# Negated maxima in one 32x32 square, moved by one transfer, and the loads of each head issued by ScalarE

**Profile.** The page is one execution under the profiler, slowest core; times in us unless marked ns, Lnnn a source line. Parts: engine busy times, 40 slices in busy tenths (PEclk is TensorE's granted clock), DMA queues, the critical chain, the costliest instruction groups (busy, mean ns, idle before and its releaser), DMA issues. The chain is left out here.

```text
span 728.8 us, 15996 instructions; the slowest of 8 cores (714.7 to 728.8 us)
## 1 busy us (share of the span) xinstructions
PE 627.1 (86%) x5727; PEld 354.2 (49%) x5727; DVE 529.5 (73%) x1070; ACT 448.5 (62%) x894; POOL 380.1 (52%) x343
## 2 busy tenths in 40 slices
PE   3734988999996989678999799999999999999984
PEld 2411322333332323245766456666666676666664
DVE  5653756557563745588896789888888888988872
ACT  4501656557563647346677577777777777777771
POOL 5500000112101003297886798888887988888750
PEclk9955999899997989889999999999999999999998
DMA  6633223233262322065330653263463446432220
GB/s 129 173 97 101 48 88 74 74 92 107 81 192 94 88 54 78 9 175 148 88 89 31 194 125 92 67 191 72 112 189 78 118 98 197 99 92 60 74 59 13
DMA packets 56550, 73.55 MB, mean 101 GB/s; under 512 B 11540, under 2 KB 37144, under 8 KB 55692
## 3 DMA queue, kind: packets, MB, share of 16 engines
q1 hardware_dynamic: 55632, 71.69, 36.7%
q10 hardware_dynamic: 840, 0.84, 0.4%
HBM read 54.80 MB, written 17.56 MB: 99 GB/s over the span
## 5 line engine op out<-in xcount | busy, mean ns | idle before, releaser
L1816 ACT ACTIVATE probs<-exp_ps 128x448 f32<-128x448 f32 x256 | 128.7, 545 | 129.0 <-PE exp_ps L1752 93.4
L1828 DVE TENSOR_REDUCE maxima<-max_ps 128x1 f32<-128x1024 f32 x112 | 135.1, 1223 | 95.3 <-PE max_ps L1712 60.8
L989 POOL TENSOR_TENSOR rn<-ss,minus_half 128x8 f32<-128x8 f32 x78 | 130.2, 1679 | 23.4 <-DVE ss L790 21.1
L996 POOL TENSOR_TENSOR t<-t 128x512 f32<-128x512 f32 x78 | 99.5, 1276 | 43.1 <-DVE t L817 42.6
L1750 PE MATMUL exp_ps<-qst,kst 85*128 85x448 bf16 x256 | 81.7, 374 | 29.1 <-DMA qst<-mrow 28.2
L441 PE MATMUL proj_ps<-wqkv,xs 128*128 128x512 f32 x156 | 82.3, 611 | 3.0 <-DVE t L817 2.3
L815 DVE TENSOR_TENSOR t<-proj_ps,rot 128x512 f32<-128x512 f32 x78 | 53.5, 686 | 20.2 <-ACT sq L660 20.2
L1750 PEld LDWEIGHTS exp_ps<-qst,kst 85*128 85x128 bf16 x256 | 21.6, 98 | 91.8 <-ACT probs L1816 53.1
L1765 PE MATMUL acc_ps<-probs,vst 128*9 128x448 f32 x512 | 64.3, 576 | 1.4 <-ACT probs L1816 1.1
L1712 PE MATMUL max_ps<-kmx,qmx 32*128 32x512 bf16 (+1 forms) x256 | 47.6, 421 | 14.9 <-DMA band<-lines 11.1
L696 ACT ACTIVATE kT<-turn_ps 64x512 f32<-64x512 f32 x80 | 47.4, 593 | 13.6 <-PE turn_ps L458 10.8
(11 more groups left out here) (209 smaller groups left out, 1217.2 us busy)
## 6 DMA issues: line engine op xcount, KB each, us to landing
vw<-v_rows SPq DMA_DIRECT2D x38, 512.0 KB, 6.4
v_rows<-vals SPq DMA_DIRECT2D x40, 256.0 KB, 2.0
wqkv<-in_L_ffn_Wqkv SPq DMA_DIRECT2D x6, 1536.0 KB, 8.7
band<-lines SPq DMA_DIRECT2D x16, 288.0 KB
kst<-k_rows SPq DMA_DIRECT2D x16, 288.0 KB
ctx_rows<-y SPq DMA_DIRECT2D x14, 224.0 KB
wo_l<-in_L_ffn_Wo SPq DMA_DIRECT2D x6, 512.0 KB, 10.1
k_rows<-parts_k SPq DMA_DIRECT2D x8, 256.0 KB
```

The lines of the kernel that those rows point to most:

```text
L989: pool.tensor_tensor(rn[:, c, :], ss[:, c, :], minus_half[:, 0:HC], ALU.pow)\
L996: pool.tensor_tensor(t1[:, c, :], t1[:, c, :], t2[:, c, :], ALU.add).then_inc(C["rot_summed"][c], 1)
L1816: act.activation(probs[step % PROBS][:, :], exp_ps[:, step % RING, 0:FRAME], ACT.Exp)\
L1828: dve.tensor_reduce(maxima[:, h % 2, qt, half:half + 1], max_ps[j % 2][:, :, :], AX.XY, ALU.max)\
```

**Timings so far.**

- time, median of 3 runs: 728.94 us (723.86 to 756.63)
- the profiled execution: 730.61 us; span of its slowest core 728.8 us
- spans of the 8 cores: 714.7 to 728.8 us
- TensorE (PE) busy: 627.1 us, 86%
- VectorE (DVE) busy: 529.5 us, 73%
- ScalarE (ACT) busy: 448.5 us, 62%
- exponentials, L1816: 128.7 us busy, 545 ns each
- reductions of maxima, L1828: 135.1 us busy, 1223 ns each
- DMA queue q1: 71.69 MB, 36.7% of 16 engines

**Reference program.**

```python
h = _layernorm(x, axis=-1) * (1 + ca) + sa
# attention, 16 heads of 8 features, x is 2048 x 128:
q, k, v = shape(h @ Wq.T), shape(h @ Wk.T), shape(h @ Wv.T)
scores = jnp.einsum('bhqd,bhkd->bhqk', q, k) * SCALING + position_bias
attn = jax.nn.softmax(scores, axis=-1)
ctx = jnp.einsum('bhqk,bhkd->bhqd', attn, v)
x = x + ga * (ctx @ Wo.T)
# then six layers of local attention and feed-forward
x = x + gb * _L0_ffn_ref(h2, ...)
```

**Change tried.** The negated maxima are taken block by block: four reductions, each of 32 partitions, write the 16 columns of one 32x32 square, which is transposed once. Row b of the result is then block b of the 448 queries, so one DMA moves rows 2 to 15 into the row of `qst`, where four DMAs with a stride over partitions did so before. The six loads of a head move from the sync engine's program to ScalarE's: those of the first three heads ahead of its loop, the others behind the exponential of step 1 of each head.

```diff
--- before.py
+++ after.py
@@ -1592,8 +1592,8 @@
         kmx = [sb(f"kmx{i}", [P, CHUNK], BF16) for i in range(BUFFERS)]
         probs = [sb(f"probs{i}", [P, FRAME]) for i in range(PROBS)]
         maxima = sb("maxima", [P, 2, FRAME_TILES, HALVES])
-        minus_max = sb("minus_max", [P, SQUARE], BF16)
-        mrow = sb("mrow", [P, SQUARE], BF16)
+        minus_max = sb("minus_max", [SQUARE, SQUARE], BF16)
+        mrow = sb("mrow", [SQUARE, SQUARE], BF16)
         stage, wo_last = last_head
         ctx4, den4, ctx_in, den_in = sums
         inverse = sb("inverse", [P, FRAME_TILES])
@@ -1612,8 +1612,9 @@
             "exp_scores", "exp_done", "summed", "staged", "rows_out",
             "groups_added", "den_step", "projected", "added")}
         FILLS = 5
-        SHIFT_DMAS = FRAME_TILES
+        BLOCKS = FRAME_TILES * P // SQUARE
         HEAD_STEPS = 3
+        LOAD_STEP = 1
 
         block = ctx.enter_context(nc.Block())
 
@@ -1642,36 +1643,17 @@
 
         @block.sync
         def _(sp):
-            def load(h):
-                par = h % BUFFERS
-
-                after(sp, S["exp_scores"], last_of(h - BUFFERS))
-                sp.dma_start(qmx[par][:, :], grouped_queries(q_rows, h)).then_inc(max_in[par], 16)
-                sp.dma_start(kmx[par][:, :], grouped_keys(k_rows, h)).then_inc(max_in[par], 16)
-                sp.dma_start(band[par][:, :, :], hankel(lines, h)).then_inc(max_in[par], 16)
-                sp.dma_start(qst[par][0:FAR, :], q_rows[h:h + 1, 0:FAR, :].rearrange("h r n -> (h r) n"))\
-                  .then_inc(exp_in[par], 16)
-                sp.dma_start(qst[par][FAR:SHIFT, :], repeated_queries(q_rows, h)).then_inc(exp_in[par], 16)
-                sp.dma_start(kst[par][FAR:SHIFT, :], repeated_keys(k_rows, h)).then_inc(exp_in[par], 16)
-
             def shift(h):
                 sp.wait_ge(S["head_step"], HEAD_STEPS * (h + 1))
-                for t in range(FRAME_TILES):
-                    first = OFF if t == 0 else 0
-                    sp.dma_start(qst[h % BUFFERS][SHIFT:SHIFT + 1, P * t + first - OFF:P * t + P - OFF],
-                                 mrow[first + t:P:SQUARE, :]).then_inc(shift_in, 16)
+                sp.dma_start(qst[h % BUFFERS][SHIFT:SHIFT + 1, :], mrow[OFF // SQUARE:BLOCKS, :]).then_inc(shift_in, 16)
 
             def store(h):
                 after(sp, S["staged"], h)
                 sp.dma_start(ctx_rows[h:h + 1].rearrange("h r g n -> g (h r) n"), stage[:, :])\
                   .then_inc(S["rows_out"], 16)
 
-            for h in range(BUFFERS - 1):
-                load(h)
             shift(0)
             for h in range(HEADS):
-                if h + BUFFERS - 1 < HEADS:
-                    load(h + BUFFERS - 1)
                 if 0 < h <= STORED:
                     store(h - 1)
                 if h + 1 < HEADS:
@@ -1741,7 +1723,7 @@
                 h, u = divmod(step, TILES)
                 par = h % BUFFERS
                 if u == 0:
-                    pe.wait_ge(shift_in, 16 * SHIFT_DMAS * (h + 1))
+                    pe.wait_ge(shift_in, 16 * (h + 1))
                     pe.wait_ge(exp_in[par], rows_loaded(h))
 
                 after(pe, S["exp_done"], step - RING)
@@ -1807,6 +1789,20 @@
                     after(act, S["projected"], FRAME_TILES - 1)
                 act.activation(stage[:, :], acc_ps[:, 0:FRAME], ACT.Copy).then_inc(S["staged"], 1)
 
+            def load(h):
+                par = h % BUFFERS
+
+                after(act, S["exp_scores"], last_of(h - BUFFERS))
+                act.dma_start(qmx[par][:, :], grouped_queries(q_rows, h)).then_inc(max_in[par], 16)
+                act.dma_start(kmx[par][:, :], grouped_keys(k_rows, h)).then_inc(max_in[par], 16)
+                act.dma_start(band[par][:, :, :], hankel(lines, h)).then_inc(max_in[par], 16)
+                act.dma_start(qst[par][0:FAR, :], q_rows[h:h + 1, 0:FAR, :].rearrange("h r n -> (h r) n"))\
+                  .then_inc(exp_in[par], 16)
+                act.dma_start(qst[par][FAR:SHIFT, :], repeated_queries(q_rows, h)).then_inc(exp_in[par], 16)
+                act.dma_start(kst[par][FAR:SHIFT, :], repeated_keys(k_rows, h)).then_inc(exp_in[par], 16)
+
+            for h in range(BUFFERS - 1):
+                load(h)
             act.wait_ge(filled, FILLS)
             for step in range(STEPS):
                 h, u = divmod(step, TILES)
@@ -1817,6 +1813,8 @@
                    .then_inc(S["exp_done"], 1)
                 if u == SUM_LAG and h:
                     keep_sums(h - 1)
+                if u == LOAD_STEP and h + BUFFERS - 1 < HEADS:
+                    load(h + BUFFERS - 1)
             keep_sums(HEADS - 1)
 
         @block.vector
@@ -1836,13 +1834,16 @@
             def head_max(h):
                 after(dve, S["max_reduced"], UNITS * h + UNITS - 1)
                 dve.wait_ge(S["head_step"], HEAD_STEPS * h + 1)
-                dve.tensor_reduce(minus_max[:, 0:FRAME_TILES], maxima[:, h % 2], AX.X, ALU.max, negate=True)\
-                   .then_inc(S["head_step"], 1)
+                per_tile = P // SQUARE
+                for b in range(per_tile):
+                    last = dve.tensor_reduce(minus_max[:, b:BLOCKS:per_tile], maxima[SQUARE * b:SQUARE * b + SQUARE, h % 2],
+                                             AX.X, ALU.max, negate=True)
+                last.then_inc(S["head_step"], 1)
 
             def turn_max(h):
                 dve.wait_ge(S["head_step"], HEAD_STEPS * h + HEAD_STEPS - 1)
                 if h:
-                    dve.wait_ge(shift_in, 16 * SHIFT_DMAS * h)
+                    dve.wait_ge(shift_in, 16 * h)
                 dve.transpose(mrow[:, :], minus_max[:, :]).then_inc(S["head_step"], 1)
 
             dve.memset(stage[:, :], 0.0).then_inc(filled, 1)
```

**Outcome.** New time over old: 1.0171, so slower.

The changed kernel is slower: 739.14 us (737.37 to 739.69, 4 runs) against 733.48 us (723.86 to 756.63, 4 runs) of before, ratio 1.0171, 95% interval 1.0104 to 1.0238. The ratio compares fast executions alone: two of the four of before, 738.02 and 756.63 us, fell in a slower state. The profiled execution took 739.69 us, with a span of 737.9 us on its slowest core.

A forecast was written before the change was run, and what follows sets the result against it. TensorE was taken to pace the attention loop, held up by the late row of maxima. Up to 33 us of waits and refills plus 7 of the first wait, less 26 of ScalarE-issue stalls, net 14 us: 715 us, range 696 to 736.

The forecast's parts named there:

- What bounds the stage: Attention loop over 16 heads: TensorE sets the pace, 12.3 us for a head that waits for nothing, 15.3 us for one that waits.
- Why the row is late: Sync engine's queue: the row's four small transfers queue behind that engine's loads, usable only 9.3 us after issue.
- The 33 us: Attention heads: they span 229.7 us against 197 at 12.3 us each, so up to 33 us are waits and refills.
- The price of issuing on ScalarE: After the second exponential: 3.8 us of issue per head, next exponential 2.7 us late, TensorE stalls 2.0 us, 26 us in all.
- The strongest way to slower: Score buffers hide nothing: TensorE loses 3.8 us in 13 heads, 49 against 40, ending at 740 us; slower by over 2%: 0.21.
- 40 us won: Attention stage: the gain expected, up to 33 us of waits and refills together with perhaps 7 us of the first wait.
- The first wait: TensorE ahead of the first head: perhaps 7 us of its 9.3 us wait for the row of maxima would go.
- The reductions on VectorE: Three extra reductions on VectorE cost about 0.5 us a head, off the path.

**Why the prediction was wrong.**

The prediction was 715 us (range 696 to 736, faster likeliest); measured were 739.14 us, a ratio of 1.0171 (1.0104 to 1.0238). The change moved the six input loads of each head from the sync engine to ScalarE, and the row of negated maxima from four transfers to one.

- **What bounds the stage: right.** A head that waits for nothing takes 12.3 us. With the row issued ahead of the store of the last head, the square kept and the loads on the sync engine, heads 1 to 9 took 12.31 us.
- **Why the row is late: this step failed.** The prediction read the 9.3 us from issue to use as "the transfers queueing behind their own engine's loads", and so counted up to 33 us of waits and refills as won once the loads are on another engine's queue. They went to another queue, and the 9.3 us stayed (160.99 to 170.33). Two things were left out.
  - The store of the last head, 128 pieces of 1792 bytes, is issued just ahead of the row and stays ahead of it in its own queue. Over heads 2 to 9 of the changed kernel the row's last piece starts 0.1 us after the store's last one. With the two exchanged in the changed kernel, the row's last piece started 4.8 in place of 8.0 us after its issue, no wait for the row was left in heads 1 to 9, and the kernel took 728.37 us, 1.0009 of before (0.9980 to 1.0038). The same exchange in the kernel before gave 0.9915 (0.9887 to 0.9944).
  - The queues share the DMA engines. The load of the keys (`kst`), 72 rows of 4 KB with an outermost size of 3, runs on some three of 16 engines for 3.8 us, and the store has 2.4 us of work there; whichever queues they stand in, together that is 6.2 us, and for 5 to 6 us ahead of the landing the DMA share is 0.20 (before) and 0.21 (changed). Splitting that one load in three DMAs in the kernel before brought heads 1 to 9 from 13.55 to 12.35 us and the time to 0.9678 of before (0.9618 to 0.9739). The Trainium skill has this in "DMA: Bandwidth & Descriptors", section "Issuing engines are not separate DMA queues": DMAs of different issuers run on the same 16 engines and interleave. The trace of the changed kernel agrees: the store's pieces (sync engine's queue) start from 162.16 to 169.65 us and those of the keys' load (ScalarE's queue) from 162.81 to 168.36.
- **The 33 us were too many besides.** Even with the row in time in heads 1 to 9 (the square, loads by the sync engine, the store behind the row) heads 10 to 15 took 84.7 us, 85.2 before; the forecast had six heads of 12.3 there.
- **The wait got worse, not only stayed.** Over heads 1 to 9 TensorE waited 7.3 us for the row before and 10.0 us in the changed kernel (means of the cores), in 6 and 8 of the 9 heads. The time from the row's issue to the next head's first product is much the same, 8.8 and 8.6 us, but the row is issued some 6.5 in place of 4.8 us after the head's first product: the sync engine first waits to store the last head's sums, and ScalarE copies these out only behind its six issues, so that the store is issued 5.9 in place of 3.8 us after that product. With the row ahead of the store in the changed kernel it was issued after 5.1 us. Both the loads and the store come some 2 us later. In heads at the upper level of TensorE's clock, the wait and its refill were 13.35 - 12.31 = 1.0 us a head and are 14.97 - 13.56 = 1.4 us.
- **The price of issuing on ScalarE: the mechanism right, the size too high.** 2.0 us a head were estimated, 26 us in all. With the row in time in both, heads took 13.56 us with the loads on ScalarE and 12.31 us with them on the sync engine: 1.2 us a head, some 16 us in 13 heads. The issue itself takes 3.8 us of ScalarE (155.48 to 159.28), as foreseen; that the three score buffers hide more of it than was thought is the likely reason, which no run separates. The strongest way to slower, 740 us, came near the measured time by luck: it set 49 us of stalls (3.8 us in 13 heads) against 40 us won, and the runs show about a third of the stalls and, after the 6.4 us ahead of the first head, no gain.
- **The first wait: right.** 7 us of its 9.3 were expected to go; it shrank to 1.7 us and the first head began 6.4 us earlier (69.2 to 62.8 us). No store is ahead of the row there, so its own queue let it pass: its last piece started at 61.5 us, while the keys' load of a later head ran on to 66.1.
- **The reductions on VectorE: right.** The four take 0.66 us where one took 0.16, and cost nothing that shows: with the square alone the time is 0.9955 of before.

The main cause of the slower time is the loads' move to ScalarE: with that half alone the kernel took 743.09 us, 1.0194 of before (1.0132 to 1.0256). Per head it costs 1.2 us of stall on ScalarE and 0.4 us of a longer wait, 14.9 us in heads 1 to 9, against 6.4 us won before the first. That it bought nothing in return in these heads, the error of the forecast, is because the store stayed ahead of the row and the DMA engines are shared. The stages behind the attention took 1.7 us more in the changed kernel's profiled execution; its cores had 22.1 us there at the lower level of TensorE's granted clock, against 19.4, and what part of the 1.7 us that explains wasn't tried.

**What to carry to other kernels.**

When a tiny transfer lands late, look at the DMA share of the stretch ahead of its landing before blaming its queue: a low share means that a few engines carry a lopsided transfer, and then the outermost size of that transfer's access is what to change. A queue of its own lets a small transfer pass bulky ones only if none stands ahead of it in that queue too; a small transfer on the critical path should be issued ahead of a bulky one that nobody awaits. Issuing DMAs from a compute engine costs its program the full issue time, 0.5 to 0.8 us each here, so it is to be set against that engine's slack at the place in question, and what is tied to a later point in that engine's loop comes later too: here the loads, and the store that waits for ScalarE's copy, by 2 us.

**What the runs showed of the hardware.**

- A DMA of 72 pieces of 4096 bytes at 160 ns whose access has the outermost size 3 took 3.9 us, which is the pace of some three of 16 engines; with the store's 128 pieces of 1792 bytes at 74 ns (outermost size 4) behind it the DMA share was 0.20 over 5 us. One row of 14 pieces had 11 of them start by 3.6 us after the issue, and three at 8 to 8.7 us.
- Within one queue a small transfer kept its place behind a load issued before it (its last piece 0.4 us after the load's last); from another queue, with nothing ahead of it there, its last piece came 2.6 us before the load's last one.
- The same six loads take 3.8 us to issue on either engine (141.21 to 144.99 on the sync engine, 155.48 to 159.28 on ScalarE).
- In a timeline, an exponential that starts late because its engine was issuing DMAs is put down to TensorE ("3.36 <-PE"): issues aren't counted as busy, and the rows of ACTq must be read beside those of ACT.
